# Seven value products of a later attention, placed in the fill of an earlier one

**Profile.** The page is one execution under the profiler, slowest core; times in us unless marked ns, Lnnn a source line. Parts: engine busy times, 40 slices in busy tenths (PEclk is TensorE's granted clock), DMA queues, the critical chain, the costliest instruction groups (busy, mean ns, idle before and its releaser), DMA issues.

```text
span 590.2 us, 13031 instructions
## 1 busy us (share of the span) xinstructions
PE 527.0 (89%) x4785; PEld 299.0 (51%) x4793; DVE 445.7 (76%) x1251; ACT 339.1 (57%) x674; POOL 216.9 (37%) x214
## 2 busy tenths in 40 slices
PE   8899999997988899988986799678999999899896
PEld 4345666665843233333333477435655655764564
DVE  5989999996467779827875899857777766587664
ACT  3588888886233156645761768347777777421302
POOL 2047777777110000000002447204787878400100
PEclk9989999999989589999998889989999999999999
DMA  8570000021100000000000211000000000000000
GB/s 227 133 223 3 2 2 3 2 108 38 37 0 0 2 1 2 1 2 2 1 1 18 90 55 54 2 1 1 1 2 2 1 3 2 1 1 2 0 1 19
DMA packets 24082, 15.40 MB, mean 26 GB/s; under 512 B 8083, under 2 KB 22230, under 8 KB 23894
## 3 DMA queue, kind: packets, MB, share of 16 engines
q1 hardware_dynamic: 24022, 14.60, 8.9%
HBM read 14.33 MB, written 0.26 MB: 25 GB/s over the span
## 4 chain that ended last, share of the span: by engine, by line
PE 49%; issue 22%; DVE 14%; POOL 8%; ACT 6%; DVEq 0%; POOLq 0%; ACTq 0%
PE pspair L484 7%; PE psM L434 6%; PE psS L458 4%; PE psO L502 3%; PE pspair L886 3%; PE pspair L633 3%; POOL PP L2230 2%; PE psO L658 2%; POOL PP L2227 2%; PE psS L406 2%; DVE Oall L1803 2%; PE pspair L458 2%; PE pspair L406 2%; ACT PP L1189 1%; PE psS L727 1%
## 5 line engine op out<-in xcount | busy, mean ns | idle before, releaser
L2218 POOL TENSOR_TENSOR ln_rs<-ln_ve,minus_half 128x4 f32<-128x4 f32 x10 | 10.2, 1022 | 224.4 <-DVE ln_ve L1423 221.2
L484 PE MATMUL pspair<-ident,PP 128*128 128x128 f32 x528 | 85.1, 284 | 6.1 <-ACT PP L1189 4.2
L484 PEld LDWEIGHTS pspair<-ident,PP 128*128 128x128 f32 x528 | 55.5, 141 | 34.3 <-issue 18.6
L1549 DVE TENSOR_TENSOR PP<-pspair,PP 128x512 f16<-128x512 f32 x68 | 46.8, 688 | 31.5 <-ACT PP L1173 31.5
L502 PE MATMUL psO<-V,PP 128*128 128x64 f16 x1536 | 65.1, 193 | 5.1 <-DVE Oall L1584 3.1
L502 PEld LDWEIGHTS psO<-V,PP 128*128 128x128 f16 x1536 | 60.5, 98 | 9.7 <-POOL PP L2230 3.9
L1249 ACT ACTIVATE PP<-pspair 128x1024 f32<-128x1024 f32 x48 | 46.5, 1021 | 31.8 <-PE pspair L644 31.8
L2227 POOL TENSOR_TENSOR PP<-acc,one 128x512 f16<-128x512 f32 x32 | 33.3, 1040 | 69.7 <-ACT acc L1171 69.6
L1189 ACT ACTIVATE PP<-scores_m,nm 128x512 f32<-128x512 f32 x68 | 49.4, 727 | 8.0 <-DVE nm L1523 4.6
L1173 ACT CAST PP<-pspair 128x512 f16<-128x512 f32 x68 | 39.5, 581 | 1.0 <-PE pspair L484 0.8
L2227 POOL TENSOR_TENSOR PP<-y_sb,one 128x512 f16<-128x512 f32 x32 | 33.3, 1040 | 17.3 <-ACT y_sb L1171 17.2
(11 more groups left out here) (499 smaller groups left out, 1221.5 us busy)
## 6 DMA issues: line engine op xcount, KB each, us to landing
W<-in_L_ffn_W SPq DMA_DIRECT2D x16, 256.0 KB, 2.9
bigw<-in_L_xattn_w_q SPq DMA_DIRECT2D x2, 512.0 KB, 5.7
bigw<-in_L_xattn_w_kv SPq DMA_DIRECT2D x1, 1024.0 KB, 5.6
V<-in_ctx SPq DMA_DIRECT2D x1, 512.0 KB, 4.1
bigw<-in_L_xattn_w_v SPq DMA_DIRECT2D x1, 512.0 KB, 5.7
mask_b<-in_mask_BxS_ff SPq DMA_DIRECT2D x1, 512.0 KB, 7.8
bigw<-in_L_xattn_w_k SPq DMA_DIRECT2D x1, 512.0 KB, 6.5
bigw<-in_L_xattn_w_o SPq DMA_DIRECT2D x1, 512.0 KB, 4.0
```

What stands on the lines that cost most here:

```text
L484: mm = pe.transpose(bank[f"T{j % 2}"][:, k * P:(k + 1) * P], Pb[j % 4][:, k * P:(k + 1) * P], ident[:])
L1549: dve.tensor_tensor(PTL[j % 4][:, 0:a.keys], ps[:, 0:a.keys], PTH[j % 4][:, 0:a.keys], ALU.subtract).then_inc(free[f"T{j % 2}"], 1)
```

**Timings so far.**

| what | value |
|---|---|
| time, median of 3 runs | 590.7 us (590.24 to 590.95) |
| the profiled execution's own time | 592.31 us |
| its span in the profile | 590.2 us |
| mean granted TensorE clock | 0.965 |
| PE busy | 527.0 us, 89% |
| DVE busy | 445.7 us, 76% |
| ACT busy | 339.1 us, 57% |
| POOL busy | 216.9 us, 37% |

**Task.**

```python
x = x + L1_xattn(layernorm(x), ctx, mask)          # 16 heads of 8
x = x + L1_ffn(x)                                  # self attention of 16 heads of 8, then 8 experts
x = x + L2_xattn(x, ctx)                           # 16 heads of 64

# L2_xattn
xn = layernorm(x) * gamma + beta
q = (xn @ w_q)                                     # (2, 256, 1024)
k, v = split(ctx @ w_kv, 2)                        # (2, 512, 1024) each: they need only the context
out = softmax(q * SCALE @ k.T) @ v                 # by head
x = x + tanh(gate) * (out @ w_out + b_out)
```

**Modification.** V2 to V8 are made in the fill of the L1 attention, on PSUM banks that are free there, in place of some of the filler products. ACT copies each whole to an f32 buffer (four in turn, in the space of two dead tiles, `ctxTm` and `maskf`), and POOL makes both f16 halves from it. V9 to V12 stand behind the L1 attention, and V13 to V15 behind the experts; these keep the old way through ACT and DVE. The waits for four of the banks move from ahead of the fill to its end.

```diff
+        FILL = (2, 3, 4, 5, 6, 7, 8)
+        V32 = [t[:, k * 512:(k + 1) * 512] for t in (ctxTm, maskf) for k in range(2)]
...
+        def pe_fill_value(pe, n, b):
+
+            c, half = n // 2, n % 2
+            pe_one(pe, f"L2.V{n}", b, ctxT[:, c * P:(c + 1) * P], bigw[:, 2, half * 512:(half + 1) * 512])
...
# natural() of pe_packed
-                if nr < a.lead:
-                    pe.matmul(pairs[0][:, 0, :], ident16[:], ident16[:].unsqueeze(1).broadcast_to([P, 4, P]),
-                              start=True, stop=True)
+                if nr < a.lead and a.mask and part == 0:
+                    pe_fill_value(pe, 6 + nr, ("S3", "T0", "T1")[nr])
+                elif nr < a.lead:
+                    for _ in range(2 if a.mask else 1):
+                        pe.matmul(pairs[0][:, 0, :], ident16[:], ident16[:].unsqueeze(1).broadcast_to([P, 4, P]),
+                                  start=True, stop=True)
...
-            spare(pe, "S0", 3)
-            for b in ("S2", "S3", "T0", "T1", "O"):
-                if fills[b]:
-                    pe.wait_ge(free[b], fills[b])
+            if a.mask:
+                pe_fill_value(pe, 5, "T1")
+            spare(pe, "S0", 1 if a.mask else 3)
+            pe.wait_ge(free["S2"], fills["S2"])
             for r in range(-a.lead, a.rounds + 2):
+                if r == 0:
+                    for b in ("S3", "T0", "T1", "O"):
+                        if fills[b]:
+                            pe.wait_ge(free[b], fills[b])
...
# pe_l1x
             pe_wide_values(pe, "L2", range(0, 2), "T0 T1")
-            spare(pe, "S0", 3)
+            pe_fill_value(pe, 2, "S3")
             pe_ln(pe, "L1x", XN[0])
-            spare(pe, "S0", 2)
+            pe_fill_value(pe, 3, "S1")
             emptied(pe, "L1x.xt")
             pe_one(pe, "L1x.q", "M", sqT[:, 0, :], XT[0][:])
-            spare(pe, "S0", 5)
+            pe_fill_value(pe, 4, "T0")
+            spare(pe, "S0", 2)
             pe_packed(pe, L1X, ["L1x.v0", "L1x.v1"])
             pe_out(pe, L1X, lambda c: sqT[:, 3, :], 1)
-            pe_wide_values(pe, "L2", range(2, 6))
+            pe_wide_values(pe, "L2", range(9, 13))
...
# pe_l2x
-            pe_wide_values(pe, "L2", range(6, 2 * NC))
+            pe_wide_values(pe, "L2", range(13, 2 * NC))
+            pe.wait_ge(sem("L2.vsplit"), len(FILL))
...
# ScalarE
+        def act_fill_value(act, n):
+
+            k = FILL.index(n)
+            ps = filled(act, f"L2.V{n}")
+            if k >= len(V32):
+                act.wait_ge(sem("L2.vsplit"), k - len(V32) + 1)
+            nc.scalar.copy(V32[k % len(V32)], ps[:]).then_inc(free_of(f"L2.V{n}"), 1)
...
# VectorE, ln_gain of L2's layer norm
-                        lows("L2", range(7, 8)), twice_normed=True)
-                for step in lows("L2", range(8, 16)):
+                        lows("L2", range(14, 15)), twice_normed=True)
+                for step in lows("L2", range(15, 16)):
                     step()
...
# GpSimd, behind rstd("L1x")
+            for k, n in enumerate(FILL):
+                half = slice(n % 2 * 512, (n % 2 + 1) * 512)
+                emptied(pool, f"L2.V{n}")
+                pool.tensor_tensor(VH[:, n // 2, half], V32[k % len(V32)], one[:].broadcast_to([P, 512]), ALU.mult)\
+                    .then_inc(sem("L2.vhigh"), 1)
+                pool.wait_ge(sem("L2.vhigh"), k + 1)
+                pool.tensor_tensor(VL[:, n // 2, half], V32[k % len(V32)], VH[:, n // 2, half], ALU.subtract)\
+                    .then_inc(sem("L2.vsplit"), 1)
             rstd("L1f")
```

More of the change, by code:

```diff
@@ L1251, in act_packed @@
             repeated_q(0)
+            if a.mask:
+                act_fill_value(act, 5)
             for c in range(halves):
@@ L1254, in act_packed @@
             for r in range(-a.lead, a.rounds + 2):
+                if a.mask and r < 0:
+                    act_fill_value(act, 6 + r + a.lead)
                 if 0 <= r < a.rounds:
@@ L1340, in _ @@
             act_wide_values(act, "L2", range(0, 2))
+            act_fill_value(act, 2)
             act_copy(act, "L1x.xt", XT[0][:])
+            act_fill_value(act, 3)
             act_high(act, "L1x.q", q16[:, 0:TOK], scale=float(DN) ** -0.5)
+            act_fill_value(act, 4)
             act_packed(act, L1X)
             act_out(act, L1X, 1)
-            act_wide_values(act, "L2", range(2, 6))
+            act_wide_values(act, "L2", range(9, 13))
             act.wait_ge(sem("L3f.angle"), 1)
@@ L1356, in _ @@
             act_moe(act)
-            act_wide_values(act, "L2", range(6, 2 * NC))
+            act_wide_values(act, "L2", range(13, 2 * NC))
+            act.wait_ge(sem("L2.vsplit"), len(FILL))
             nc.scalar.activation(warm[:], one[:], ACT.Exp)
@@ L1814, in l1f @@
             def l1f():
-                ln("L1f", X, XN[1], lows("L2", range(2, 3)))
-                for step in lows("L2", range(3, 6)):
+                ln("L1f", X, XN[1], lows("L2", range(9, 10)))
+                for step in lows("L2", range(10, 13)):
                     step()
@@ L1893, in l1f @@
                 dve.wait_ge(sem("L1g.added"), 2)
-                ln_gain("L1gn", acc, "L1_ffn_ln2_g", lambda t: X[:, t, :], X, "L1gn.xn", lows("L2", range(6, 7)))
+                ln_gain("L1gn", acc, "L1_ffn_ln2_g", lambda t: X[:, t, :], X, "L1gn.xn", lows("L2", range(13, 14)))
                 dve.wait_ge(sem("L1gn.xn"), NT)
```

**Estimate beforehand.** The prediction took a chain through DVE, ACT and PE at the start of the second wide attention as the limit. It summed 590.7 - 8.8 + 2.5 - 1.9 = 582.5 us, range 578.8 to 587.0.

**Outcome.** The edit hardly moved the run time (-0.44%).

The changed kernel takes 588.9 us at the median, the kernel before 591.7 us in the same sessions (20 runs each): a ratio of 0.9956, 95% interval 0.9938 to 0.9974. It is 2.8 us faster, where 8.2 us had been forecast. Two of the changed kernel's runs, 740.6 and 1981.7 us, are slow ones and stand outside the ratio. The profiled execution agrees: its span is 587.2 us, against 590.2.

A forecast was written before the change was run, and what follows sets the result against it.

The forecast's parts named there:

- the chain through DVE, ACT and PE: Start of the second wide attention: this chain, not one engine's throughput, is the limit; remaining value products delay the transposed copy.
- 8.8 us less 2.5 us for a half clock behind PE's idle stretch: Start of the second wide attention: query's low half 8.8 us earlier; half clock after PE idles gives back about 2.5 us.
- the fill gives 1.9 us: Fill of the 8-wide attention: denser PE work keeps the clock up for some score rounds, worth 0 to 3, counted 1.9 us.
- the sentence that ACT is idle, POOL has no other work, and the halvings end before anyone needs them: Fill of the 8-wide attention: ACT idle, POOL otherwise free, seven halvings at 2.2 us finish before they are needed.
- the strongest way to a slower kernel: Fill stays at half clock, rounds grow from 2.45 to about 4.3 us, together 592 us; slower given 0.03.
- the products placed earlier push the query back by 2 us of their own: Part of the slower case, in the fill: earlier value products delay the query by 2 us more.

**Why the prediction was wrong.**

**Main cause of the outcome.** Moving seven value products away from the start of the wide attention gave 6.1 us there, and POOL's halvings (the operations that split a copied value into two f16 parts), put into the fill of the 8-wide attention, made that fill 5.1 us longer, of which a higher clock in the rounds behind it gave 2.6 back: while POOL worked, five of DVE's ten small angle operations took about 1.0 us instead of 0.17, each until a POOL operation ended. They stand ahead of the query's low half, on which PE waited for 4.1 us. With POOL's work held until that low half was made, and nothing else changed, the kernel took 585.3 us (median of 4 runs) instead of 588.9. With POOL's work added alone to the kernel before, it rose from 591.6 to 596.9 us.

**That the chain through DVE, ACT and PE bounds the start of the wide attention, and that the products stand in its way: right.** With the seven values simply left out of the kernel before, the stretch from the normalised input to the first row maximum fell from 15.5 to 9.5 us.

**Its size, 8.8 us less 2.5 us for a half clock behind PE's idle stretch, 6.3 us: right.** The changed kernel measured 15.49 - 9.38 = 6.1 us. The 2.5 us stood as an estimate without a working, but its parts are there: the query product took 2.05 us where 1.10 is its full speed, and from the end of the query's low half to the first row maximum it was 3.47 us where it had been 1.97, together 2.45.

**That the fill gives 1.9 us, with POOL's halvings in it put at nothing: the step that failed.** It had two halves. The half on the clock held: in the changed kernel the two score rounds behind the fill took 6.41 us at a clock of 1.00, where they had taken 9.05 at 0.55, and with POOL's work held back the clock stayed at 1.00 through the fill too; fill and rounds together then became 2.8 us shorter than before. The half that failed was the sentence that ACT is idle, POOL has no other work, and the halvings end before anyone needs them. It asked whether POOL is free and who waits for its results, and not whom POOL holds up while it works. The fill took 25.62 us instead of 20.50. So fill and rounds grew by 2.5 us instead of shrinking by 1.9; those 4.4 us are most of the 5.4 by which the forecast was off.

**That the strongest way to a slower kernel is a fill at half clock, with rounds of 4.3 us: seen in one execution.** With fillers added on PE ahead of the wide attention, and no change in the fill, the profiled execution ran the fill at a clock of 0.71, value products of 2.08 us and rounds of 4.05 us (ACT's copies of the values, 198.79, 202.84 and 206.89). In the changed kernel's profiled execution the rounds took 2.55 us. In both, PE first idles some 4.1 us for the query's low half and then restarts at half clock; in one the clock rises within about 4 us, in the other it stays low for most of the fill. With POOL held back the idle stretch is gone and the one profiled fill is at 1.00. That POOL's work, by way of this idle stretch, also makes the fill at half clock possible is argued from three executions, not shown. That the products placed earlier push the query back by 2 us of their own was not seen: with POOL's work held back its low half started 6.79 us after the layer norm's statistics, as in the kernel before.

**What to carry to other kernels.**

Work for POOL beside DVE is not free because POOL is idle and its results are early: list what DVE does at that time, and see whether small operations between SBUF tensors stand on a chain there. A DVE operation of 0.17 us can cost the length of the POOL operation beside it, 1 us here, so start POOL's work behind the last of them. Here one wait put it behind the ten on the query's chain; two others further on, between the row maxima and the scores, were still held in the profiled run, one of them for 1.01 us instead of 0.20. And read such a wait by comparing an operation's duration with its usual one, for the profile books it as busy time.

**What the runs showed of the hardware.**

In the fill, a DVE operation on 16 elements per partition, SBUF to SBUF, took 0.17 us with POOL idle and 0.96 to 1.04 us when it began within some 0.2 us of the start of a POOL operation with tensors in SBUF, and behind it; it ended 0.02 to 0.04 us behind POOL's. It held for `TENSOR_SCALAR`, `TENSOR_TENSOR`, `SCALAR_TENSOR_TENSOR` and a cast of 128x8 (1.11 us instead of 0.18). The row maxima, which read PSUM, kept their time beside POOL: 0.69 us for the one that began at 198.33 in the changed kernel, inside a POOL operation of 197.97 to 199.01. The Trainium skill, page "SBUF — State Buffer", section "SBUF: two separate sides", says that VectorE and GpSimd share one pair of SBUF ports as an exclusive lock, which a VectorE operation needs in a 2-port mode or with two SBUF inputs (the latter only against a GpSimd operation that reads SBUF, as the halvings do), and that whichever starts first holds the pair for its whole instruction while the other is blocked. The end times above agree with it; in which mode the operations with one input ran, the trace does not show.

Also unexpected was how much the clock of one and the same stretch can differ: 0.93 and 0.71 in the fill, in executions of two kernels that are alike up to there, 25.6 and 29.1 us.
